# Some row maxima of attention taken by ScalarE copies and a GpSimd tree instead of VectorE reductions

### Which function is being tuned?

```python
def _L0_attn_a_ref(x, Wq, Wk, Wv, Wo):
    ...
    attn = jnp.einsum('bhqd,bhkd->bhqk', Q, K) * SCALE
    attn = jnp.where(causal, attn, -jnp.inf)
    attn = jax.nn.softmax(attn, axis=-1)
    out = jnp.einsum('bhqk,bhkd->bhqd', attn, V)
...
def _L0_ffn_ref(x, ...):
    xn = _ln(x, ln1_g, ln1_b)
    qkv = xn @ Wqkv + bqkv
    ...
    scores = jnp.einsum('bqhd,bkhd->bhqk', q, k) / jnp.sqrt(jnp.float32(dh))
    attn = jax.nn.softmax(scores, axis=-1)
    ctx = jnp.einsum('bhqk,bkhd->bqhd', attn, v).reshape(b, s, d)
    x = x + ctx @ Wo + bo
    ...
```

### What does the change do?

For chosen groups one or two units ("sides": the last 128 queries, pair 0 or pair 1 of the heads) are taken from VectorE. TensorE still makes their scores, but one head at a time into the ring of three score banks; ScalarE copies each head's 512 scores to SBUF; GpSimd then halves the copy nine times, forming the maximum of two halves as max(a - b, 0) + b in three instructions, 27 per unit. In a full attention every group but the first has the side of pair 1, and every group but the first two also that of pair 0: 29 units. In the causal attention the groups behind a group of the longest block have both and those behind one of the second longest have one: 10 units. Two semaphores of an earlier phase are merged into one, without a change of its work.

```diff
+SIDE_STEP = 4
...
     for i, (b, g) in enumerate(groups):
+        if i:
+            for pair in range(2 if not causal or groups[i - 1][0] == NQ - 1 else 1 if groups[i - 1][0] == NQ - 2 else 0):
+                st = start[i - 1] + (SIDE_STEP if pair else 0 if causal else -GAP)
+                if st >= 0:
+                    sides.append((st, (i, CT - 1, pair, 0 if causal else PARTS - 1)))
...
+                    if (i, tt, pair, part) in [side for st, side in sides]:
+                        continue
                     shapes.append((i, tt, pair, part, width, causal and UNIT * part + width == seen))
...
+        for k, (at_step, side) in enumerate(sides):
+            if st in (at_step, at_step + 1):
+                e["jobs"].append(("side", (k, st - at_step)))
...
+        def pe_side(pe, job):
...
+            bank_free(pe, n)
+            pe_spread_done(pe, 2 * g + pair, part, b)
...
+            pe.matmul(bank(bank_of[n]), q, keys_of, start=True, stop=True).then_inc(s["filled"], 1)
+
+        def act_side(act, job):
...
+            act.wait_ge(s["filled"], n + 1)
+            if k >= 2 and h == 0:
+                act.wait_ge(s["tree"], 3 * LEVELS * (k - 1))
+            act.copy(SIDE[k % 2][:, h, :], bank(bank_of[n])).then_inc(s["drained"], 1)
+
+        def pool_side(pool, k):
...
+            pool.wait_ge(s["drained"], place["side", (k, 1)] + 1)
+            for level in range(LEVELS):
+                n = UNIT >> (level + 1)
+                if level:
+                    pool.wait_ge(s["tree"], 3 * (LEVELS * k + level))
+                pool.tensor_tensor(now[:, :, 0:n], now[:, :, 0:n], now[:, :, n:2 * n], ALU.subtract).then_inc(s["tree"], 1)
+                pool.wait_ge(s["tree"], 3 * (LEVELS * k + level) + 1)
+                pool.tensor_scalar(now[:, :, 0:n], now[:, :, 0:n], 0.0, None, ALU.max).then_inc(s["tree"], 1)
+                pool.wait_ge(s["tree"], 3 * (LEVELS * k + level) + 2)
+                dst = now[:, :, 0:n] if n > 1 else mx_[:, i % 2, tt, 2 * pair:2 * pair + 2, part:part + 1]
+                pool.tensor_tensor(dst, now[:, :, 0:n], now[:, :, n:2 * n], ALU.add).then_inc(s["tree"], 1)
...
         def dve_maxima(dve, i, u_end):
             b, g = groups[i]
             dve.wait_ge(s["max"], u_end)
+            if sides and i:
+                dve.wait_ge(s["tree"], 3 * LEVELS * sum(1 for st, side in sides if side[0] <= i))
...
                 for st, e in sched:
+                    for k, (at_step, side) in enumerate(sides):
+                        if st == at_step + 2:
+                            pool_side(pool, k)
...
                         if kind == "spread":
                             act_spread(act, i)
+                        elif kind == "side":
+                            act_side(act, i)
...
                             pe_spread(pe, i)
+                        elif kind == "side":
+                            pe_side(pe, i)
```

More of the change, by code:

```diff
@@ L56, in attention_schedule @@
     steps = [(i, kt) for i, (b, g) in enumerate(groups) for kt in range(keys[b])]
-    units, made = [], [0.0]
+    units, made, sides = [], [0.0], []
     for i, (b, g) in enumerate(groups):
+        if i:
[3 more added lines that the diff above has]
+                    sides.append((st, (i, CT - 1, pair, 0 if causal else PARTS - 1)))
         shapes = []
@@ L102, in attention_schedule @@
         hand[tail + 1 + k] = op or ("", 0)
-    return keys, groups, start, steps, units, early, sched, hand, tail
+    return keys, groups, start, steps, units, sides, early, sched, hand, tail
 def build(nc, x, a_wq, a_wk, a_wv, a_wo, l_wqkv, l_bqkv, l_wo, l_bo, ln1_g, ln1_b, f_wqkv, f_bqkv,
@@ L513, in attention @@
         s = phase_sems("attention", (*(f"spread{n}" for n in range(3)), "st", "mv", "ve", "rstd", "xh", "turned", "xt", "qk", "a0", "r1", "a1", "a2k", "a2q", "vp", "vt", "u",
-                                     "filled", "drained", "score", "max", "part", "minus", "rows", "pv", "kept", "rcp", "done", "masked", "bv", "bvo", "bo", "uve", "ur",
+                                     "filled", "drained", "score", "max", "part", "minus", "rows", "pv", "kept", "rcp", "done", "masked", "bv", "bvo", "bo", "tree",
                                      *(f"g_{n}" for n in HAND), *(f"h_{n}" for n in HAND)))
-        keys, groups, start, steps, units, early, sched, hand, tail = attention_schedule(causal)
+        keys, groups, start, steps, units, sides, early, sched, hand, tail = attention_schedule(causal)
         n_steps, n_groups = len(steps), len(groups)
@@ L767, in pool_residual @@
         def pool_residual(pool):
-            pool.tensor_scalar(VE[:, :], var, 1e-5, None, ALU.add).then_inc(s["uve"], 1)
-            pool.wait_ge(s["uve"], 1)
+            pool.tensor_scalar(VE[:, :], var, 1e-5, None, ALU.add).then_inc(s["u"], 1)
+            pool.wait_ge(s["u"], 1)
             if ready:
@@ L774, in pool_residual @@
                 pool.wait_ge(s["xh"], TILES)
-            pool.tensor_tensor(RSTD[:, :], VE[:, :], MHALF[:, :], ALU.pow).then_inc(s["ur"], 1)
-            pool.wait_ge(s["ur"], 1)
+            pool.tensor_tensor(RSTD[:, :], VE[:, :], MHALF[:, :], ALU.pow).then_inc(s["u"], 1)
+            pool.wait_ge(s["u"], 2)
             for i in range(TILES):
@@ L779, in pool_residual @@
                                    ALU.subtract, ALU.mult).then_inc(s["u"], 1)
-            pool.wait_ge(s["u"], TILES)
+            pool.wait_ge(s["u"], TILES + 2)
             u = U[:, :].rearrange("p (t d) -> p t d", d=D)
@@ L793, in attention, with pe_spread_done @@
         spread_seen, drained_seen = set(), [0]
+        def pe_spread_done(pe, j, keys_chunk, queries_chunk):
+            for w, c in ((0, keys_chunk), (1, queries_chunk)):
+                if ("spread", (w, j, c)) in place:
+                    if place["spread", (w, j, c)] >= drained_seen[0]:
+                        drained_seen[0] = place["spread", (w, j, c)] + 1
+                        pe.wait_ge(s["drained"], drained_seen[0])
+                elif batch_of(w, j, c) not in spread_seen:
+                    spread_seen.add(batch_of(w, j, c))
+                    pe.wait_ge(s[f"spread{batch_of(w, j, c)}"], n_batch[batch_of(w, j, c)])
@@ new lines, in attention @@
+        SIDE = [arena(16384 + 2 * UNIT * i, 2 * UNIT).rearrange("p (h k) -> p h k", h=2) for i in range(2)]
+        LEVELS = UNIT.bit_length() - 1
+        def pe_side(pe, job):
+            k, h = job
+            i, tt, pair, part = sides[k][1]
+            b, g = groups[i]
+            n = place["side", job]
+            bank_free(pe, n)
+            pe_spread_done(pe, 2 * g + pair, part, b)
+            q = qt_[half(h, MROW), 2 * g + pair, CHUNK * b + P * tt:CHUNK * b + P * tt + P]
+            keys_of = kt_[half(h, MROW), 2 * g + pair, UNIT * part:UNIT * part + UNIT]
+            pe.matmul(bank(bank_of[n]), q, keys_of, start=True, stop=True).then_inc(s["filled"], 1)
@@ new lines, in act_side @@
+        def act_side(act, job):
+            k, h = job
+            n = place["side", job]
+            act.wait_ge(s["filled"], n + 1)
[3 more added lines that the diff above has]
+        def pool_side(pool, k):
+            i, tt, pair, part = sides[k][1]
+            now = SIDE[k % 2]
+            pool.wait_ge(s["drained"], place["side", (k, 1)] + 1)
[9 more added lines that the diff above has]
+                pool.tensor_tensor(dst, now[:, :, 0:n], now[:, :, n:2 * n], ALU.add).then_inc(s["tree"], 1)
@@ L1070, in _ @@
                         if not causal:
-                            dve.wait_ge(s["u"], TILES + 1)
+                            dve.wait_ge(s["u"], TILES + 3)
                         after.dve_out(dve, op[1], op[1])
```

### Where does the old version spend its time?

How to read it: one execution, slowest core, us unless ns; L and a number is a source line. 1 busy time by engine, 2 the same in 40 slices (tenths; PEclk the granted TensorE clock), 3 DMA queues, 4 the chain that set the end, 5 groups by cost and what they waited for, 6 DMA issues and landing times. The chain is left out here.

```text
span 2268.2 us, 37104 instructions
## 1 busy us (share of the span) xinstructions
PE 2029.7 (89%) x13815; PEld 684.6 (30%) x13815; DVE 1816.5 (80%) x2255; ACT 1635.5 (72%) x3314; POOL 309.1 (14%) x559
## 2 busy tenths in 40 slices
PE   7878999977999999999988868689999999999886
PEld 3322222231222222222236744312222222222375
DVE  6778899739999999999823478699999999997333
ACT  5667888873888888888863432558888888888633
POOL 2211111132000000000012243500000000000122
PEclk9889999997999999999988979879999999999889
DMA  4310000003000000000011100140000000001011
GB/s 101 75 25 2 2 1 2 1 10 61 11 1 1 2 1 1 1 1 1 2 42 53 41 1 1 23 55 3 1 1 1 1 1 1 1 1 39 5 57 55
DMA packets 42230, 39.04 MB, mean 17 GB/s; under 512 B 6085, under 2 KB 34850, under 8 KB 42066
## 3 DMA queue, kind: packets, MB, share of 16 engines
q1 hardware_dynamic: 40018, 32.63, 7.0%
q0 software_dynamic: 2048, 4.20, 0.6%
HBM read 14.52 MB, written 7.86 MB: 10 GB/s over the span
## 5 line engine op out<-in xcount | busy, mean ns | idle before, releaser
L889 DVE TENSOR_REDUCE MX<-PS 128x2 f32<-128x1024 f32 (+2 forms) x1344 | 1526.8, 1180 | 108.8 <-PE PS L817 71.8
L947 ACT ACTIVATE AR<-PS 128x512 f32<-128x512 f32 (+2 forms) x2688 | 1349.7, 589 | 210.0 <-PE PS L837 208.3
L817 PE MATMUL PS<-KT,QT 48*128 48x512 bf16 (+3 forms) x2688 | 845.0, 386 | 64.7 <-DVE MX L889 53.7
L837 PE MATMUL PS<-QT,KT 51*128 51x512 bf16 (+2 forms) x2688 | 801.1, 379 | 44.6 <-ACT AR L947 11.4
L850 PE MATMUL PS<-AR,V 128*9 128x512 f32 (+3 forms) x5376 | 689.0, 585 | 3.2 <-ACT AR L947 2.2
L837 PEld LDWEIGHTS PS<-QT,KT 51*128 51x128 bf16 x2688 | 203.0, 94 | 778.6 <-ACT AR L947 645.8
L817 PEld LDWEIGHTS PS<-KT,QT 48*128 48x128 bf16 x2688 | 187.9, 94 | 310.2 <-DVE MX L889 288.8
L850 PEld LDWEIGHTS PS<-AR,V 128*9 128x9 f32 x5376 | 80.1, 88 | 161.7 <-issue 135.7
L908 POOL CAST MP<-NM 128x16 bf16<-128x16 f32 x48 | 9.5, 198 | 744.2 <-DVE NM L896 744.2
L935 POOL TENSOR_TENSOR XH<-AR,RC 128x128 f32<-128x128 f32 x48 | 19.5, 406 | 606.6 <-PE PS L837 480.6
L1498 ACT ACTIVATE AR<-PS,AR 128x128 f32<-128x128 f32 x192 | 54.4, 372 | 41.3 <-PE PS L1550 41.3
(11 more groups left out here) (206 smaller groups left out, 1380.5 us busy)
## 6 DMA issues: line engine op xcount, KB each, us to landing
KT<-AR SPq DMA_DIRECT2D x36, 128.0 KB
QT<-AR SPq DMA_DIRECT2D x48, 96.0 KB
QT<-in_L_ffn_W_dram SPq DMA_DIRECT2D x2, 2048.0 KB, 8.3
AR<-slot_in_dram SPq DMA_DIRECT2D x12, 256.0 KB, 4.3
slot_out_dram<-AR SPq DMA_DIRECT2D x48, 64.0 KB, 1.5
W2S<-in_L_ffn_W_dram SPq DMA_DIRECT2D x8, 256.0 KB, 4.9
slot_in_dram<-AR SPq DMA_DIRECT2D x1, 1536.0 KB, 7.3
QT<-AR SPq DMA_DIRECT2D x96, 6.0 KB
```

Of the source, the lines that this page charges most:

```text
L817: ins = pe.matmul(dst, q, k, start=True, stop=not diagonal)
L837: pe.matmul(dst[:, lo:CHUNK], k, q, start=True, stop=True).then_inc(s["filled"], 1)
L889: dve.tensor_reduce(mx_[:, i % 2, tt, 2 * pair:2 * pair + 2, part], src, AX.X, ALU.max).then_inc(s["max"], 1)
L947: act.activation(dst, bank(bank_of[n])[:, lo:CHUNK], ACT.Exp, scale=SCALE).then_inc(s["drained"], 1)
```

### How long did it take before?

| | before |
|---|---|
| time, median of 3 | 2270.51 us (2268.51 to 2279.1) |
| profiled execution, its own time | 2269.9 us |
| span in the trace | 2268.2 us |
| mean granted TensorE clock | 0.948 |
| TensorE busy | 2029.7 us (89%) |
| VectorE busy | 1816.5 us (80%) |
| ScalarE busy | 1635.5 us (72%) |
| GpSimd busy | 309.1 us (14%) |
| line 889, VectorE, reductions of units | 1344 of 1180 ns, 1526.8 us |
| line 947, ScalarE, exponentials | 2688 of 589 ns, 1349.7 us |

### Did it help?

New time over old: 1.0284, so slower.

| | before | after |
|---|---|---|
| time, median of 3 | 2270.51 us | 2336.84 us (2332.55 to 2339.45) |
| span in the trace | 2268.2 us | 2337.4 us |
| VectorE busy | 1816.5 us (80%) | 1747.9 us (75%) |
| ScalarE busy | 1635.5 us (72%) | 1700.4 us (73%) |
| GpSimd busy | 309.1 us (14%) | 1136.2 us (49%) |

The ratio of after to before is 1.0284 (95% interval 1.0256 to 1.0311): 66 us slower.

The account below looks back on a forecast made before the run. It took a TensorE and ScalarE loop through three score banks as the limit: 136 copies x 0.36 = 49 us added, nothing for VectorE's relief or GpSimd's tree, so 2318 us, range 2262 to 2342 us.

Parts of the forecast that it names:

- The pace: Full attentions: a TensorE and ScalarE loop through three score banks closes at 2.37 us and is the limit, without VectorE time.
- The cost of one copy: ScalarE, head of a step: each of 136 new copies lengthens the loop by 0.36 us, 49 us in all.
- VectorE's relief: All attentions: 68 units removed, about 83 us of VectorE at 1.219 us each, all becoming idle time.
- The stand-in: ScalarE's small copy of reference rows, 0.57 us, makes its step 2.74 us instead of 2.38 us; taken as nearest row.
- The prediction's rival: VectorE holds the pace: 68 units return up to 1.2 us each; about 2232 us; chance of over 0.5% faster 0.16.
- The tree: GpSimd: 27 small operations should end before the group's last maximum, so nothing was added.

### Why was the prediction right in direction and short in size?

**The pace: right, as far as it was tested.** The prediction said that the full attentions' steps of 2.37 us (128 keys each) are paced by a loop of TensorE and ScalarE through three score banks, although VectorE was busy for 308.2 of 320 us there. With VectorE's reductions halved (1219 to 693 ns), VectorE idled 135.6 us of 320 us and a group of 16 steps took 39.29 us, as before; with the 68 units that the change takes from VectorE (each the reduction of 128 queries x 512 keys of two heads) dropped, and nothing put in their place, it took 39.28 us. So neither VectorE nor TensorE's matmuls for its units set the pace. That ScalarE's time is part of the loop is shown by shorter copies, below. That its length hangs on there being three score banks is read from the waits and not shown: no run gave the ring a fourth bank. The Trainium skill ("Perfetto Trace Analysis", "Identifying the Most-Contended Engine") says to find the bottleneck by the highest occupancy, for TensorE not by the busy share of its matmuls, and to optimize that engine first. In this stage, with TensorE's matmuls (312.8 of 320 us) set aside, that reading would send one to VectorE, at 96%, and the run with halved reductions shows that no time of the stage was to be had there.

**The main cause: new work at the head of a step, on that loop.** The change adds 136 ScalarE copies of 512 columns, one for each head of each of the 68 units, and a TensorE matmul for each in the ring of score banks. Each copy sits in ScalarE's and TensorE's order ahead of a step's first exponential. A step with one lasts 2.86 us instead of 2.37 us, and a full group with four of them 41.34 us instead of 39.29 us; between its first and its last group the two full attentions account for 58.9 us of the 69.2 us between the two profiled spans. Cutting the copies from 512 columns to 2 took the kernel from 2332.06 to 2290.63 us, both with GpSimd's tree of 27 operations for each unit cut to three: the copies' length is 41 us of the cost. The matmuls, their turns in the ring and the short copies are 2290.63 - 2258.20 = 32 us more, against the kernel in which the units are dropped. No run moved the copies to another place in the step. But a copy of the same length in the same kernel, that of a finished context, whose input does not wait for TensorE there, made its step only 0.19 us longer (2.56 us).

**The cost of one copy: undersized.** The prediction took 0.36 us from the step with the rows copy (the small copy, 12 x 512, that puts a group's maxima beside its queries), hence 136 x 0.36 = 49 us and 2318 us; the measured time was 2336.84 us, near the upper end of the stated range. A copy of the change costs 0.49 us, or 0.59 us where it meets the rows copy. For the whole kernel the runs put copies, matmuls and turns at 2332.06 - 2258.20 = 74 us in place of 49 us. That 136 x 0.49 = 67 us lies so near the measured 66 us is in part luck: it leaves out some of this cost and the tree's, and VectorE's relief makes up for them. The stand-in was wrong in one detail that its own row showed: the rows copy stood behind a pause of 0.19 us, while the new copy stands behind the full 0.31 us. The missing 0.12 us is, within rounding, the gap between 0.36 and 0.49 us. What mattered was how early a copy can start, and not only that it sits in the same place. The 0.49 us itself is less than the copy's 0.59 us because the following exponential starts before the copy's end. The Trainium skill ("ScalarE: Activation LUTs", "What ACT_TABLE_LOAD costs") gives an overlap of about 93 ns between back-to-back activations; this trace agrees for a copy before an exponential, with a copy of 0.59 us and 0.49 us to the next start.

**VectorE's relief: wrong in the causal attention.** The prediction counted it as nothing. In the full attentions that held. Over the whole kernel, leaving the 68 units out returned 14 us (2272.16 to 2258.20 us), of which the causal attention gave 377.48 - 365.94 = 11.5 us. Halving the reductions also shortened the causal attention, to 359.64 us, so there VectorE does hold part of the time. The prediction's rival, that VectorE holds the pace everywhere, had each unit return up to 1.2 us, 82 us in all; 14 us is a sixth of that, so the relief hid only part of the cost. The rival's time of 2232 us does not follow from its own terms either: all 82 us back and half of the copies' 49 us paid give about 2213 us.

**The tree: nearly, but not quite, free.** The prediction added nothing for GpSimd. With the tree cut to three small operations the regular full group stayed at 41.34 us, so there it is free. In the causal attention one group took 36.00 us with the whole tree and 31.13 us with the short one: a tree of 14.3 us ended too late, and VectorE (2.35 us) and then TensorE (3.07 us) waited for it. Over the whole kernel the tree costs about 5 us by the two ratios to the kernel before, 1.0284 with the whole tree and 1.0260 with the short one; their intervals overlap, so this size is not settled.

The two errors on relief and tree (-14 us and about +5 us) run against each other. In all, dropping the units gives -14 us, the matmuls with short copies +32 us, the copies' length +41 us and the tree about +5 us. These are successive differences between the runs, so that they add up to about the measured 66 us is no confirmation of its own.

### What carries over to other kernels?

An engine that is busy for 96% of a stage need not be what paces it: look for a second chain that closes at the same period, and see whether the step gets shorter when the busy engine's work is halved. Work moved to an engine with idle time is only free if it fits into the idle time where it falls; here ScalarE's pause of 0.31 us in each step was a wait for TensorE, stayed as it was before copies that wait for TensorE too, and they came on top (0.49 us of 0.59 us); a copy whose input was ready started without the pause and cost 0.19 us. When a similar job in the profile is the measure for a new one, compare also the pause ahead of it.

### What was not expected of the hardware?

- How little VectorE's load mattered at 96%: a full group took 39.29 us with its reductions whole, and 39.29 us with the reductions filling 181.0 of 320 us.
- In the changed kernel TensorE's clock fell behind the late tree: after TensorE had waited for VectorE (2.58 us without a matmul), value products of 1.05 us took 1.89 us. The granted clock of that 9 us window was 0.78, after 1.00 in the one before; from 270.4 to 276.9 us it was 0.50, the lower of its two levels (1.2 GHz). The group took 4.87 us longer than with the short tree, twice VectorE's wait of 2.35 us. The clock also fell where no tree was waited for: it was 0.62 from 291 to 295 us and 0.57 from 403 to 407 us, in the two groups that took 1.4 us longer than with the short tree.
- With the copies cut to two columns, the new matmul for the second head of a unit (rows 64 and up of the array) and the step's first score (rows 0 and up) started 0.01 us apart, and the exponentials came 0.06 us later; the new matmul for the first head of a unit and the step's first score, both on rows 0 and up, started 0.23 us apart, for 0.21 us. The Trainium skill ("TensorE: Matmul & The Clock Gate", "The mechanism") says that matmuls on differing row groups overlap; the trace agrees in these rows.
